# A table of interleaving counts and earlier function-table loads in a four-layer kernel

### What does this kernel compute?

```python
    xn = _layernorm(x, axis=-1)
    s = _L0_attn_ref(xn, ...)            # linear attention with 16 heads
    g = _silu(_L0_ffn_ref(xn, ...))      # three cycles of a coupling network, GELU and sigmoid
    x = x + s * g
    xn = _layernorm(x, axis=-1)
    s = _L1_attn_ref(xn, ...)            # two time-mix layers
    g = _silu(_L1_ffn_ref(xn, ...))      # two layers: windowed attention and a GELU feed-forward
    x = x + s * g
    xn = _layernorm(x, axis=-1)
    s = _L2_attn_ref(xn, ...)            # state-space scan, 16 states
    g = _silu(_L2_ffn_ref(xn, ...))      # 4 experts, SiLU
    x = x + s * g
    xn = _layernorm(x, axis=-1)
    s = _L3_attn_ref(xn, ...)            # below
    g = _silu(_L3_ffn_ref(xn, ...))      # the coupling network again
    return x + s * g

    def _L3_attn_ref(...):
        ...
        scores = jnp.einsum('bhnd,bhmd->bhnm', q, k) / jnp.sqrt(jnp.float32(D))
        aw = jax.nn.softmax(scores, axis=-1)
        topk = max(1, int(N * TOPK_RATIO))
        kth = jax.lax.top_k(aw, topk)[0][..., -1:]
        mask = (aw >= kth).astype(aw.dtype)
        aws = aw * mask
        aws = aws / (aws.sum(-1, keepdims=True) + 1e-08)
        o_s = jnp.einsum('bhnm,bhmd->bhnd', aws, v)
        ...
```

### What was edited?

The rates are replaced by a string with a digit in base 36 for each of the 221 steps of A: so many steps of B follow it. The digits sum to 19 over layer 0 (the rates gave about 31), 124 over layer 1 (104), 43 over layer 2 (57; of these 20 in the state scan instead of 5, and 23 before it instead of 51) and 60 over layer 3 (52). The sum is 246, so stream B still ends within A. The largest digit is 10, three places before the end. `table` is called ahead of the waits of the function and not behind them, at all sites, and takes other tables that serve as well. GpSimd no longer waits for `mask` 5 before stream A. The moved calls all look like those shown.

```diff
-ROOM = {"hop": 1.8, "l0": 1.0, "pj": 0.8, "at0": 0.8, "at1": 0.8, "at2": 0.7, "wo": 1.5, "ffn": 1.3,
-        "moe": 1.5, "state": 0.1, "states": 0.1, "busy": 0.3}
+SEARCH = ("0000121010201010400102030061222132002315133021100010021020111100310040301011151143300012022100200201"
+          "2001020110007210042001004013200020100100200021110110202000000100110010011011111001101020022004103001"
+          "02322010332522800a015")
 def weave(a, b):
-    room = 0.0
-    for kind in a or ():
-        room += ROOM[kind]
-        while b is not None and room >= 1.0:
-            room -= 1.0
+    for n, _ in enumerate(a or ()):
+        for _ in range(int(SEARCH[n], 36) if b is not None and n < len(SEARCH) else 0):
             next(b, None)
     for _ in b or ():
         pass
...
-        def table(name):
-            if now[0] != name:
+        def table(name, *also):
+            if now[0] != name and now[0] not in also:
                 nc.scalar.preload_act_table_set(name)
                 now[0] = name
...
-        def exp_table():
-            if now[0] not in (LN, TANH):
-                table(LN)
...
                 for k in range(3):
+                    table(GELU)
                     a.wait_ge(*S("cn1", k + 1))
-                    table(GELU)
                     act(self.h1, b, ACT.Gelu, bias=W(lay + "_cn_b1")).then_inc(S["cn1_gelu"], 1)
...
+                    table(GELU, TANH, SILU)
                     a.wait_ge(*S("cn4", k + 1))
                     if k:
                         a.wait_ge(*S("cycle_c", k))
-                    table(GELU)
                     act(self.th, b, ACT.Tanh, bias=couple[:, n, 0:1], scale=0.5).then_inc(S["tanh"], 1)
...
+                table(TANH, GELU, SILU)
                 a.wait_ge(*S("r", i + 1))
-                table(TANH)
                 act(L.sr, A[3], ACT.Tanh, scale=0.5).then_inc(S["sr"], 1)
...
             def exponent(p, e):
                 q, r, groups, heads = place(p)
+                table(LN, TANH)
                 a.wait_ge(*SB("nmx", 2 * p + e + 1))
                 if p:
                     a.wait_ge(*SB("pp", 2 * (p - 1) + e + 1))
-                exp_table()
                 act(ex[e], sc[slot(p, e)], ACT.Exp, scale=SC, bias=nmx[:, slot(p, e):slot(p, e) + 1],
                     accum_out=zs[:, q, heads[e]:heads[e] + 1]).then_inc(SB["ex"], 1)
...
-        def a_pool(g, first):
-            if not first:
-                g.wait_ge(*SB("mask", 5))
+        def a_pool(g):
```

More of the change, by code:

```diff
@@ L524, in act_silu @@
             def act_silu(self, a, dst):
+                table(SILU)
                 a.wait_ge(*self.S("cycle", 3))
-                table(SILU)
                 act(dst, self.o, ACT.Silu).then_inc(self.S["gate"], 1)
@@ L606, in act @@
                 yield
+                table(LN)
                 a.wait_ge(*S("op_var", 1))
-                table(LN)
                 act(self.rs, A[1], ACT.Ln, bias=C("eps5")).then_inc(S["op_ln"], 1)
@@ L2200, in _ @@
                 def _(g):
-                    weave(a_pool(g, first) if item else None, b_pool(g) if search else None)
+                    weave(a_pool(g) if item else None, b_pool(g) if search else None)
             marks.settle()
```

### Where does the old version spend its time?

How to read it: one execution, slowest core, us unless ns; L and a number is a source line. 1 busy time by engine, 2 the same in 40 slices (tenths; PEclk the granted TensorE clock), 3 DMA queues, 4 the chain that set the end, 5 groups by cost and what they waited for, 6 DMA issues and landing times. The chain is left out here.

```text
span 5858.7 us, 58221 instructions
## 1 busy us (share of the span) xinstructions
PE 4234.7 (72%) x16676; PEld 1933.8 (33%) x16676; DVE 3994.7 (68%) x7874; ACT 3039.3 (52%) x5809; POOL 2527.5 (43%) x2356
## 2 busy tenths in 40 slices
PE   5776777767777677766777677776777767777676
PEld 1331234323342234422343223432244322332233
DVE  3325567776677766776667857678566786677798
ACT  3434455555555555545554555555555554565543
POOL 1103244454445344453443534436344363444466
PEclk8885788778886888858778678876787768887655
DMA  1000000000000000000000000000000000000000
GB/s 72 1 22 0 4 1 22 1 1 5 1 22 0 3 3 1 22 0 3 3 1 22 0 3 3 22 1 0 5 1 22 1 0 5 1 22 1 2 1 3
DMA packets 7995, 44.07 MB, mean 8 GB/s; under 512 B 848, under 2 KB 848, under 8 KB 7248
## 3 DMA queue, kind: packets, MB, share of 16 engines
q1 hardware_dynamic: 7632, 39.89, 1.8%
HBM read 37.52 MB, written 2.36 MB: 7 GB/s over the span
## 5 line engine op out<-in xcount | busy, mean ns | idle before, releaser
L2105 POOL TENSOR_SCALAR top<-top,m 128x512 f32<-128x512 f32 x512 | 808.1, 1578 | 1255.3 <-DVE m L2042 1171.5
L2042 DVE MAX8 m<-top 128x8 f32<-128x512 f32 x2048 | 1292.9, 679 | 8.3 <-ACT top L1972 7.6
L2046 DVE MATCH_REPLACE8 top<-m,top 128x512 f32<-128x512 f32 x1536 | 1026.0, 675 | 0.2
L296 PE MATMUL bank<-arena,weights 128*128 128x512 f32 (+7 forms) x1200 | 689.5, 688 | 286.8 <-ACT arena L510 56.6
L296 PE MATMUL bank<-arena,consts 128*128 128x512 f32 (+1 forms) x966 | 713.6, 835 | 72.9 <-POOL arena L1643 23.6
L2111 POOL TENSOR_TENSOR top<-top 128x512 f32<-128x512 f32 x512 | 661.6, 1292 | 24.5 <-ACT top L1980 6.5
L1910 PE MATMUL bank<-consts,top 128*128 128x128 f32 x2048 | 420.7, 342 | 247.2 <-POOL top L2111 192.5
L296 PE MATMUL bank<-arena 128*64 128x128 f32 (+4 forms) x3328 | 502.9, 370 | 119.9 <-ACT arena L1084 61.7
L1987 ACT ACTIVATE top<-bank 128x512 f32<-128x512 f32 x512 | 304.9, 596 | 473.8 <-PE bank L1910 473.3
L317 ACT ACT_TABLE_LOAD x358 | 459.3, 1283 | 110.3 <-PE bank L296 102.0
L1910 PEld LDWEIGHTS bank<-consts,top 128*128 128x128 f32 x2048 | 302.5, 175 | 569.6 <-POOL top L2111 341.3
(11 more groups left out here) (261 smaller groups left out, 6377.0 us busy)
## 6 DMA issues: line engine op xcount, KB each, us to landing
arena<-experts_dram SPq DMA_DIRECT2D x32, 768.0 KB, 6.6
weights<-weights_dram SPq DMA_DIRECT2D x1, 6982.0 KB, 19.6
hold<-x_dram SPq DMA_DIRECT2D x9, 256.0 KB, 2.7
out_dram<-x_out SPq DMA_DIRECT2D x9, 256.0 KB, 3.5
consts<-consts_dram SPq DMA_DIRECT2D x1, 1759.5 KB, 23.3
rot<-consts_dram SPq DMA_DIRECT2D x1, 1024.0 KB, 25.3
```

Source lines behind the costliest of these rows:

```text
L296: return nc.tensor.matmul(o, lhsT, rhs, start=start, stop=stop)
L2042: nc.vector.max(m8[:, slot(p, e), k], src).then_inc(SB["top"], 1)
L2046: nc.vector.match_replace(wk_[e], m8[:, slot(p, e), k], sc[slot(p, e)] if k == 0 else wk_[e], -3e38).then_inc(SB["rest"], 1)
L2105: nc.gpsimd.tensor_scalar(pp[e], sc[slot(p, e)], m8[:, slot(p, e), TOPK // 8, 0:1], None, ALU.is_ge).then_inc(SB["kept"], 1)
```

### What were the times without the change?

| what | us |
|---|---|
| median of 3 runs (5808.37 to 5865.23) | 5811.5 |
| the profiled execution's own time | 5860.48 |
| span in the profile | 5858.7 |
| PE, DVE, ACT, POOL busy | 4234.7, 3994.7, 3039.3, 2527.5 |
| ScalarE function-table loads, 358 of 1283 ns | 459.3 |

### What did the forecast say?

No engine was taken to bound a turn; about 190 us of waits from the fixed order were the cost. From 5811 us, 55 for loads and 126 for the order were subtracted: 5630 us, range 5450 to 5790.

### What happened to the run time?

Faster: a run takes 6.2% less time than it did.

The changed kernel takes 5477.93 us, median of 4 runs, against 5835.54 us of the kernel before in as many runs (5808.37 to 5865.23; the 5811 us that the prediction starts from was the median of the first three). One of the four was disturbed (7045.27 us) and is in no comparison; the others lie between 5463.92 and 5481.84. This is a ratio of 0.9378, 95% interval 0.9301 to 0.9455, 358 us less. The profiled execution's own time is 5474.02 us.

The account below looks back on a forecast made before the run.

Parts of the forecast that it names:

- the number of loads: Function table loads on ACT: their number follows the new order and was expected within 10% of 358.
- the loads in front of the waits: ACT's table loads issued ahead of waits: at most 105 us of idle time disappears, taken as 55 us, mostly waits for PE.
- The order itself is what costs.: Seven woven turns: no engine bounds them; about 190 us a turn are waits where the fixed order holds an engine.
- A alone: The stretch ahead of the woven turns, like B alone behind them: it gains only from the loads.
- The order, a net gain of 126 us over seven turns.: Woven turns: finer placement of B's steps wins 28 us elsewhere, net 18 us a turn, 126 us over seven.
- The scan, a loss of 10 us a turn.: State scan: DVE already busy 21 of 25 us, B's steps cost about 1.2 us each; a turn may lose 10 us.
- The way to slower: B's bursts of up to 10 steps block A, the scan takes 19 us: 5930 us; slower by over 1%, chance 0.08.

### Why was the prediction right?

It was right in its outcome and its range, in part by luck: one step, the number of loads, failed, and three terms were off in size.

**The cause.** The time fell from 5835.54 to 5477.93 us because the new table places the steps of stream B between those of stream A so that the two hold the engines for each other less. With the new table alone the kernel took 5557.46 us, 290 us less than the kernel before beside it (5847.29). Places count without any change in the number of loads: the same string moved by one step of A gives 5988.89 us, 511 us worse with the same groups of B, the same 274 loads and the same busy times of DVE, ACT and GpSimd within 1.1%; and the old totals spread evenly give 5745.01 us against 5830.55 at the old rates, both with 358 loads. Stream B moved three steps ahead gives 6108.44 us, and the new totals spread evenly over the same parts 5747.91. Some 108 of the 290 us may be the 84 table loads fewer that the new order needs (an estimate, below), and some 80 us came with the loads in front of the waits and GpSimd's wait that is gone.

**"The order itself is what costs."** Right. PE and DVE were busy 511.18 and 498.44 us of the last turn's 696.0; after the change they were busy 503.19 and 501.26 of 654.9. The mean turn went from 703.7 to 648.6 us, so 55 us of waits and of slower matmuls went away in each of seven turns. A alone (621.1 us against 622.1) and B alone did not change, as was said.

**The order, a net gain of 126 us over seven turns.** Right in sign, too small: the order alone gives 44.5 us a turn (703.7 to 659.2), 311 us over seven in the profiles and 290 in the medians. The prediction took 28 us a turn out of 190 us of waits with no row behind it. Counting how many steps go into which part did not show the gain either: with the old totals and with the new ones, both spread evenly, the kernel takes 5745.01 and 5747.91 us (the latter with 56 loads fewer). What the new totals gained in the expert part they paid in layer 1 and in the scan.

**The scan, a loss of 10 us a turn.** Right in direction, half the size: its part went from 88.9 to 93.4 us for some 15 more steps of B. That part in the last turn before, and then after (window, length, busy us of PE, PEld, DVE, ACT, POOL with counts, PEclk, DMA):

```profile
5357.70:5446.30 88.60, 54.93 (x96) 16.01 (x96) 73.05 (x81) 36.14 (x58) 60.72 (x37) 0.52 0.00 0
```

```profile
4965.30:5059.10 93.80, 60.30 (x156) 21.17 (x156) 89.99 (x116) 43.42 (x75) 73.28 (x50) 0.63 0.00 0
```

DVE does 16.9 us more in 5.2 us more, so most of the added steps went into its idle time. The prediction's 21 of 25 us held for the stretch that it read; at 89.99 of 93.8 us DVE is now nearly full.

**The loads in front of the waits, 55 us.** Mis-sized. The reasoning halved the 105 us of idle time before the loads, but that idle time says little. With the old rates, the loads in front and GpSimd's wait for stream B taken out gave 17 us together, within noise (5847.29 to 5830.55), though the idle time before loads fell from 110.3 to 6.4 us; layer 0 alone won 3.3 of the 4.3 us a turn. With the new table the same two edits gave 80 us (5557.46 to 5477.93). Of these, 5.0 us a turn came in layer 0, where hardly any load had waited: there GpSimd had been held by its wait for stream B, and its first product started 18.9 us into a turn instead of 10.5. That is some 35 us of the 80, for a wait that the prediction put at nothing, and leaves some 40 for the loads. The split is an estimate from the parts of the turn; no run made one of these two edits without the other.

**The number of loads, within 10% of 358.** This step failed. It is 274, 23% less, and the new order alone does that, since `table` emits a load only where the next function needs a table that is not loaded, and the order says which function is next. The prediction said that the number follows the order, did not count it, and put no term for it into the sum. With every load doubled the kernel took 5815.66 us, and a turn 44.8 us longer for 35 loads of 1.283 us. At that price the missing 12 a turn are worth some 15 us, about a third of what the order gave, or 108 us over seven turns.

**The way to slower** (bursts block A). It did not happen: layer 3, with the digits 8 and 10, went from 101.7 to 103.4 us for 8 more steps of B. But it was nearer than it looked: one place off, the same bursts make layer 3 take 120.1 us, and the whole kernel is slower than before.

**Where the time ended in the range.** The forecast was 181 us less and the time fell by 358, so 5478 lies only 28 us above the lower end of 5450. Nothing in the sum reached so far down; only its width covered a term for the order that was less than half of what the order gave, the fewer loads within it, and the missing term for GpSimd's wait. To that extent it held by luck.

What stays open: how the 290 us of the order divide between fewer loads (some 108 us, estimated) and places, since no run kept this order and took loads away.

The Trainium skill, page "Perfetto Trace Analysis", section "Optimization Strategy", says that interleaving regimes with different most-contended engines may improve performance. Both kernels here interleave. Moving more of stream B into the scan, where PE was busy 54.93 of 88.6 us, did not pay by itself (5747.91 against 5745.01 us); what paid was where in the order each step stood.

### What carries over to other kernels?

Where two streams share in-order engines and none of them is full, counts per stage said little here: the places of the steps against their partners decided, and a table fitted to one kernel can be worse than none after an edit that shifts it, even by one step (511 us here). Predict such a change by what it does to the waits between the streams' own links, and check a proposed fit by moving it by one; where it falls apart, the fit is to this kernel alone. Count the table switches of the new order ahead of time: the program's text fixes them, and an added one cost from 0.4 us (layer 1) to 1.9 us (layer 0) here, 1.28 in the mean of a turn. And look at what each engine waits for at the start of a turn: one wait of GpSimd cost some 5 us a turn in the new order, about as much as it gained by moving all its loads in front of the waits.

### What did the hardware show that was not expected?

**A table load has no tail.** ACT around two loads in the timeline of the changed kernel (start, us, engine, line, operation, tiles, count, idle time before):

```profile
5129.52 0.60 ACT L1981 ACTIVATE top<-bank 128x512 f32<-128x512 f32 x1 [0.78 <-PE bank L1904]
5130.13 1.28 ACT L315 ACT_TABLE_LOAD   x1
5131.43 0.72 ACT L1974 ACTIVATE top<-top,nmx 128x512 f32<-128x512 f32 x1
...
5151.17 1.28 ACT L315 ACT_TABLE_LOAD   x1
5152.46 0.69 ACT L623 ACTIVATE arena<-bank,consts 128x512 f32<-128x512 f32 x1
```

The copy ends at 5130.12, the load starts at 5130.13 and ends at 5131.41, and the exponential starts at 5131.43. With every load doubled, 35 more in a turn made it 44.8 us longer, which is their own length (44.9) as well. The Trainium skill, page "ScalarE: Activation LUTs", section "What ACT_TABLE_LOAD costs", gives 1283 ns for the load and about 1380 ns of drain with it. The first figure is what the rows show; the second does not appear here, neither in the timeline nor in the price, and the measurement decides.

**Matmuls got cheaper as PE's waits shrank.** The granted clock of the whole span was 0.767 before, 0.802 in the changed kernel and 0.754 with the table's string moved by one place, and PE's busy time 4234.7, 4080.4 and 4316.0 us at the same 16676 matmuls. In these three, PE was idle for 1624, 1392 and 1671 us of the span, and the less it was idle, the more of full speed (2.4 GHz) it was granted. It is no strict rule: with stream B three steps ahead PE was idle for 1801 us at a clock of 0.759. No run held the clock and changed the order, so how much of the gain is the clock's own was not measured.
